# Attention with experts on one core: compact softmax denominators spread by a matmul, values copied by quarters, and a new order of scatters

## The diff under test

The denominators are gathered in 64 columns of bank 7: eight selections `vseg` put block `2j + half` of the queries on row `seg_no` of each head's eight rows. VectorE inverts these 64 columns (`invert`), GpSimd spreads them to 512 columns with zeros off the owning row (`spread_rec`), TensorE multiplies by `same_head`, which is one within a head (`spread_reciprocals`), and VectorE multiplies the result with the values (`scale`). The denominators are made in the next batch's quads 0 and 1, inverted in its quad 1 and scaled in its quad 3; the output projection and its addition come one batch later than before. Values are projected with 32 tokens of a block as weights, so that ScalarE copies them in four instructions instead of sixteen. The counts of the routing are made in bank 7 after the first scores of batch 1, `xn` is added to `x_sb` by ScalarE in the first batch (as a scale and a bias of `x`) and no longer by GpSimd, and three scatters come ahead of everything else of batch 1. Keys are projected a quad earlier and values a quad later. Declarations of buffers and semaphores are left out.

```diff
...
@@ -117,7 +122,10 @@
         pT_all = sb("pT", [P, NQ + 1, 2 * G * QB])
         q_now = sb("q_now", [P, S])
         ends_of_b = sb("ends_of_b", [P, 3, S])
-        rec, o_now, attnT = (ends_of_b[:, n] for n in range(3))
+        rec_wide, o_now, attnT = (ends_of_b[:, n] for n in range(3))
+        vseg_diag = vseg[:].rearrange("p a b -> p (a b)").rearrange("p (r y) -> p r y", r=DH)[:, :, 0:QB].rearrange(
+            "p r (c d) -> p r c d", c=4)[:, :, :, 0]
+        vseg_of = vseg[:].rearrange("p a b -> p (a b)")[:, 0:DH * QB].rearrange("p (r y) -> p r y", r=DH)
         flat_pT = pT_all[:].rearrange("p n c -> p (n c)")
         pT_of_quad = flat_pT[:, 0:NQ * 2 * G * QB].rearrange("p (j c) -> p j c", j=QUADS)
 
...
@@ -186,11 +194,12 @@
         y_rows = y_dram.rearrange("(b p n) d -> p b (n d)", b=B, p=P)
 
         TURN_BANK = (2, 6, 7, 6, 7, 6, 7, 6)
-        SENT_AT = ((4, 6),) + ((3, 6),) * 6
-        V_AT = ((), range(0, 1), range(1, 2), range(2, 4))
+        SENT_FIRST = 3
+        SENT_AT = ((2, 7),) * 5 + ((2, 6),) * 2
+        V_AT = ((), (), range(0, 2), range(2, 4))
         GPSIMD_SUMS = (3, 6)
         FIRST = RING - 2
-        OUT_AT, INVERT_AT, ADD_AT = 3, 1, 4
+        REC_AT, OUT_AT, INVERT_AT, SCALE_AT, ADD_AT = 1, 3, 0, 2, 4
         TURNS = (SLOT_TILES - 1 - FIRST) // RING
 
         def wait(engine, semaphore, count):
@@ -216,13 +225,13 @@
             y_of_b = y_in[b].rearrange("p (t c d) -> p t c d", t=TB, c=2)
             return x_sb[:, b * TB:(b + 1) * TB, :], y_of_b[:, :, 0], y_of_b[:, :, 1]
 
-        def v_part(n, c):
-
-            return ps[QB * n:QB * (n + 1), 0, :].rearrange("p (t g h d) -> p t g h d", t=TB, g=G, h=4)[:, :, :, c, :]
-
-        def v_diag(u, n, c):
-
-            return vbd[QB * c:QB * (c + 1), u].rearrange("p (t n) g d -> p t n g d", n=4)[:, :, n, :, DH * c:DH * (c + 1)]
+        def v_part(c):
+
+            return ps[QB * c:QB * (c + 1), 0, :].rearrange("p (a d) -> p a d", d=DH)
+
+        def v_diag(u, c):
+
+            return vbd[QB * c:QB * (c + 1), u].rearrange("p n g d -> p (n g) d")[:, :, DH * c:DH * (c + 1)]
 
         def s_banks(j):
 
@@ -375,15 +384,12 @@
                 nc.gpsimd.tensor_scalar(zrow[:, t, 0:D], xn[:, t, :], rstd[:, 1, t:t + 1], 1.0,
                                         ALU.mult, ALU.mult).then_inc(z_ready, 1)
 
-            def normalise(b):
-                gp.wait_ge(rec_sb, 2 * (b + 1))
-                gp.wait_ge(o_out, b + 1)
-                nc.gpsimd.tensor_tensor(attnT, o_now, rec, ALU.mult).then_inc(o_sb, 1)
-
-            def add_xn(b):
-
-                at = slice(b * TB, (b + 1) * TB)
-                nc.gpsimd.tensor_tensor(x_sb[:, at, :], x_sb[:, at, :], xn[:, at, :], ALU.add).then_inc(x_plus, 1)
+            def spread_rec(b):
+                gp.wait_ge(rec_few_sb, b + 1)
+                wait(gp, rec_ps, b)
+                nc.gpsimd.tensor_tensor(rec_wide.rearrange("p (r q) -> p r q", r=DH),
+                                        rec_few[:].unsqueeze(1).to_broadcast([P, DH, 2 * QB]),
+                                        seg[:].unsqueeze(2).to_broadcast([P, DH, 2 * QB]), ALU.mult).then_inc(rec_sb, 1)
 
             def scatter(first, last):
 
@@ -403,22 +409,28 @@
                                           zrow[:, t, :], None).then_inc(sent, 16)
 
             queries(1, 1)
-            for b in range(6):
-                add_xn(b)
-            rows_sent = 0
+            step(nc.gpsimd.memset(vseg[:], 0.0))
+            step(nc.gpsimd.tensor_copy(vseg_diag, vmask[:, :, 0].unsqueeze(1).to_broadcast([P, DH, 4])))
+            gp.sem_inc(segs, 1)
+            same = same_head[:].rearrange("p (b d) -> p b d", d=DH)
+            step(nc.gpsimd.memset(same_head[:], 1.0))
+            step(nc.gpsimd.affine_select(out=same, in_=same, compare_op=ALU.is_ge, fill=0.0, base=0,
+                             pattern=[[-DH, P // DH], [0, DH]], channel_multiplier=1))
+            step(nc.gpsimd.affine_select(out=same, in_=same, compare_op=ALU.is_ge, fill=0.0, base=DH - 1,
+                             pattern=[[DH, P // DH], [0, DH]], channel_multiplier=-1))
+            gp.sem_inc(heads, 1)
+            scatter(0, SENT_FIRST)
+            rows_sent = SENT_FIRST
             for b in range(1, B):
                 if b + 1 < B:
                     queries(b + 1, (b + 1) % 2)
-                if b == 1:
-                    for late in range(6, B):
-                        add_xn(late)
                 for part in range(2):
                     more = SENT_AT[b - 1][part]
                     scatter(rows_sent, rows_sent + more)
                     rows_sent += more
                     if part == 0:
-                        normalise(b - 1)
-            normalise(B - 1)
+                        spread_rec(b - 1)
+            spread_rec(B - 1)
 
             last_row = gp.to_reg(2 * TOKENS - 1)
 
@@ -460,12 +472,11 @@
                     nc.scalar.activation(kz[:, u, h, QB:QB + S], ps[:, bank, :], ACT.Identity,
                                          bias=kbias[:, h:h + 1], scale=kmask[:, h:h + 1]).then_inc(k_sb, 1)
 
-            def values(b, u, quadrants):
-                if quadrants:
+            def values(b, u, slots_of_head):
+                if slots_of_head:
                     act.wait_ge(v_ps, b + 1)
-                for n in quadrants:
-                    for c in range(4):
-                        nc.scalar.activation(v_diag(u, n, c), v_part(n, c), ACT.Copy).then_inc(v_sb, 1)
+                for c in slots_of_head:
+                    nc.scalar.activation(v_diag(u, c), v_part(c), ACT.Copy).then_inc(v_sb, 1)
 
             def deviations(n, t0, t1):
                 act.wait_ge(var_ready, n + 1)
@@ -505,6 +516,15 @@
                 wait(act, o_sb, b)
                 nc.scalar.activation(o_now, ps[:, 6, :], ACT.Copy).then_inc(o_out, 1)
 
+            def plus_xn(first, last):
+
+                act.wait_ge(mean_ready, 2)
+                act.wait_ge(xn_ready, EARLY)
+                act.wait_ge(xn_late, NT - EARLY)
+                for t in range(first, last):
+                    nc.scalar.activation(x_sb[:, t, :], x_sb[:, t, :], ACT.Identity, bias=offset[:, t:t + 1],
+                                         scale=rstd_up[:, t:t + 1]).then_inc(x_plus, 1)
+
             def first_sequence():
                 exponentials(0, 0)
                 turned_xn(4)
@@ -516,12 +536,14 @@
                 queries(1)
                 act.wait_ge(lg_d, 1)
                 nc.scalar.activation(R["e"], R["d"], ACT.Exp).then_inc(lg_e, 1)
+                keys(1, 1)
                 values(1, 1, range(0, 2))
                 act.wait_ge(m2_ready, 1)
                 nc.scalar.activation(r1["e2"][:], r1["m2"][:], ACT.Exp).then_inc(e2_ready, 1)
+                values(1, 1, range(2, 4))
+                plus_xn(0, 2 * TB)
                 exponentials(3, 3)
-                values(1, 1, range(2, 4))
-                keys(1, 1)
+                plus_xn(2 * TB, NT)
 
             def sequence(b, u, last):
                 for j in range(QUADS):
@@ -530,7 +552,7 @@
                         queries(b + 1)
                     if j == 1:
                         values_out(b - 1)
-                    if j == 2 and not last:
+                    if j == 1 and not last:
                         keys(b + 1, 1 - u)
                     if not last:
                         values(b + 1, 1 - u, V_AT[j])
...
@@ -706,7 +729,7 @@
             def expert_tiles():
 
                 v.wait_ge(counts_ready, 1)
-                nc.vector.tensor_copy(cnt[:], ps[:, 1, :].rearrange("p (a e t) -> p a e t", a=2, e=E)).then_inc(cnt_out, 1)
+                nc.vector.tensor_copy(cnt[:], ps[:, 7, :].rearrange("p (a e t) -> p a e t", a=2, e=E)).then_inc(cnt_out, 1)
                 v.wait_ge(cnt_out, 1)
                 link(nc.vector.tensor_tensor_scan(cum[:].rearrange(flat), carry[:].rearrange(flat),
                                                   cnt[:, 1].rearrange(flat), 0.0, ALU.mult, ALU.add))
@@ -730,6 +753,7 @@
                     link(nc.vector.tensor_reduce(r1["slf"][:], R["key"], AX.X, ALU.add))
                     link(nc.vector.tensor_copy(slot[:, c], r1["slf"][:]))
                 v.sem_inc(slots_ready, 1)
+                link(nc.vector.tensor_reduce(seg[:], ident[:].rearrange("p (b r) -> p r b", r=DH), AX.X, ALU.add))
 
             def maxima(k, j):
                 s = j % 2
@@ -747,44 +771,49 @@
                 v.wait_ge(p_sb, k + 1)
                 nc.vector.transpose(pT_of_quad[:, j], pexp[:, j % 2]).then_inc(pT_sb, 1)
 
-            def invert(b, half):
-                v.wait_ge((den_ps, o_ps)[half], b + 1)
-                wait(v, o_sb, b)
-                at = slice(half * S // 2, (half + 1) * S // 2)
-                nc.vector.reciprocal(rec[:, at], ps[:, 7, at]).then_inc(rec_sb, 1)
+            def invert(b):
+                v.wait_ge(o_ps, b + 1)
+                wait(v, rec_sb, b)
```

(153 more changed lines are left out.)

## What the kernel has to compute

```python
def reference(x, Wq, bq, Wk, bk, Wv, bv, Wo, bo, gamma, beta, Wg, bg, W1, b1, W2, b2):
    xn = _layernorm(x)
    x = x + attention(xn) + ffn(xn)
    return x

def attention(x):
    Q, K, V = (proj(Wq, bq), proj(Wk, bk), proj(Wv, bv))       # heads of 8
    scores = jnp.einsum('bhqd,bhkd->bhqk', Q, K) / scale
    allowed = (col <= row) & (row - col < 32)
    attn = jax.nn.softmax(jnp.where(allowed, scores, -jnp.inf), axis=-1)
    return jnp.einsum('bhqk,bhkd->bhqd', attn, V).merge_heads() @ Wo.T + bo

def ffn(x):
    xn = _layernorm(x) * gamma + beta
    logits = xn @ Wg.T + bg
    tp, ti = jax.lax.top_k(softmax(logits), 2)
    tp = tp / (sum(tp) + EPS_TOPK)
    w = sum(one_hot(ti, 8) * tp)
    h = gelu(einsum('td,efd->tef', xn, W1) + b1)
    return x + einsum('ted,te->td', einsum('tef,edf->ted', h, W2) + b2, w)
```

## The kernel as it stood

| what | us |
| --- | --- |
| time, median of 3 runs (lowest to highest) | 366.06 (365.55 to 369.06) |
| the profiled execution's own time | 364.29 |
| its span in the profile | 362.6 |
| busy in the span: PE, DVE, ACT, POOL | 276.7, 249.8, 247.9, 209.4 |
| maxima of batch 1, quad 0 start | 62.22 |
| maxima of batch 2, quad 0 start | 81.83 |
| maxima of quad 2 start, batches 2 to 7 | 89.71, 106.94, 124.17, 141.41, 158.64, 178.49 |
| GpSimd's first scatter starts | 71.67 |
| granted clock of TensorE, 100 to 160, 160 to 175, 175 to 190, 190 to 205 | 1.00, 0.89, 0.84, 0.81 |

### One profiled run, no edit

One profiled execution on the slowest core, in us unless ns is written; L12 is line 12 of the kernel. 1 busy time (PEld: TensorE's weight loads), 2 busy tenths in 40 slices (PEclk: granted clock), 3 DMA queues, 4 the chain that ended last, 5 costly groups with the idle time before them and its releaser, 6 DMA issues.

```text
span 362.6 us, 10357 instructions
## 1 busy us (share of the span) xinstructions
PE 276.7 (76%) x3354; PEld 232.8 (64%) x3355; DVE 249.8 (69%) x477; ACT 247.9 (68%) x823; POOL 209.4 (58%) x286
## 2 busy tenths in 40 slices
PE   0868608859796969786755799999999999999200
PEld 0458404546554646464534799999999999999100
DVE  5996899878989898989791654555545554454074
ACT  5378423887989898987541578888888788878200
POOL 6789950687686858777361345445554554545333
PEclk9999955989999999999697999999999999999855
DMA  7489912411111101135003022222222222221297
GB/s 201 122 155 184 166 28 56 179 44 40 32 40 37 42 22 40 46 72 239 31 29 76 21 53 63 73 73 64 66 68 71 62 65 68 73 59 45 53 408 241
DMA packets 34885, 31.82 MB, mean 88 GB/s; under 512 B 4750, under 2 KB 31249, under 8 KB 34598
## 3 DMA queue, kind: packets, MB, share of 16 engines
q1 hardware_dynamic: 26310, 20.84, 23.9%
q0 software_dynamic: 4320, 8.47, 6.9%
q10 hardware_dynamic: 4224, 2.10, 1.9%
HBM read 16.03 MB, written 15.81 MB: 88 GB/s over the span
## 4 chain that ended last, share of the span: by engine, by line
PE 51%; ACT 12%; DVE 12%; issue 9%; POOL 8%; DMA 5%; SPq 1%; DVEq 0%; POOLq 0%; ACTq 0%
PE ps L1081 18%; PE ps L1090 17%; ACT vbd L468 4%; ACT pexp L498 4%; PE ps L928 3%; POOL x_sb L386 3%; DVE negm L738 3%; POOL slot_rows L402 2%; PE ps L1062 2%; DMA vbd<-expert_rows 2%; DVE st L613 2%; PE ps L956 2%; DVE pT L748 2%; ACT kz L460 2%; PE ps L905 2%
## 5 line engine op out<-in xcount | busy, mean ns | idle before, releaser
L429 POOL DMA_INDIRECT expert_rows<-y,xg x71 | 69.2, 975 | 67.1 <-ACT y L560 64.5
L552 ACT ACTIVATE hT<-ps,w_now 128x128 f32<-128x128 f32 x284 | 81.0, 368 | 18.4 <-PE ps L1081 17.8
L1081 PE MATMUL ps<-xgT,w_now 128*128 128x128 f32 x568 | 77.2, 280 | 2.1 <-issue 1.8
L498 ACT ACTIVATE pexp<-ps,negm 128x64 f32<-128x64 f32 x256 | 55.9, 332 | 32.0 <-DVE negm L738 31.6
L1090 PE MATMUL ps<-w_sb,hT 128*128 x568 | 75.2, 275 | 0.5 <-DVE y_sum_b L816 0.5
L402 POOL DMA_INDIRECT slot_rows<-zrow,slot x64 | 62.4, 975 | 17.6 <-issue 17.3
L1081 PEld LDWEIGHTS ps<-xgT,w_now 128*128 128x128 f32 x568 | 70.3, 195 | 3.1 <-issue 2.0
L1090 PEld LDWEIGHTS ps<-w_sb,hT 128*128 128x128 f32 x568 | 69.1, 192 | 0.8 <-issue 0.7
L816 DVE TENSOR_TENSOR y_sum_b<-ps,b_all 128x128 f32<-128x128 f32 x71 | 20.7, 291 | 57.9 <-PE ps L1090 57.8
L738 DVE TENSOR_REDUCE negm<-ps 128x16 f32<-128x1024 f32 x32 | 38.3, 1196 | 12.5 <-PE ps L928 12.4
L560 ACT ACTIVATE y<-y_sum_b,xg 128x128 f32<-128x128 f32 x71 | 28.5, 402 | 18.3 <-DVE y_sum_b L816 18.3
(11 more groups left out here) (161 smaller groups left out, 361.0 us busy)
## 6 DMA issues: line engine op xcount, KB each, us to landing
slot_rows<-zeros SPq DMA_DIRECT2D x9, 520.0 KB, 12.9
xg<-slot_rows SPq DMA_DIRECT2D x71, 65.0 KB
w_sb<-in_w SPq DMA_DIRECT2D x1, 2064.0 KB
w_sb<-in_w SPq DMA_DIRECT2D x1, 2048.0 KB, 9.2
pT<-expert_rows SPq DMA_DIRECT2D x4, 512.0 KB, 5.0
vbd<-expert_rows SPq DMA_DIRECT2D x4, 512.0 KB, 7.8
out<-x_sb ACTq DMA_DIRECT2D x8, 256.0 KB, 5.1
expert_rows<-y,xg POOLq DMA_INDIRECT x71
```

What stands on the lines that cost most here:

```text
L429: gp.indirect_dma_start(y_dram, bass.IndirectOffsetOnAxis(ap=xg[:, n, D + 1:D + 2].bitcast(I32), axis=0), y[:, n % YRING, :], None, bounds ...
L498: ins = nc.scalar.activation(pexp[:, s, 64 * c:64 * c + 64], ps[:, 2 + 2 * s, 64 * c:64 * c + 64], ACT.Exp, bias=negm[:, s, c:c + 1])
L552: nc.scalar.activation(hT[:, r % 2, c], ps[:, r % 2, P * c:P * (c + 1)], ACT.Gelu, bias=w1_now[:, r % 2, DF + c:DF + c + 1]).then_inc(hT_s ...
L1081: ins = mm(ps[:, r % 2, P * c:P * (c + 1)], w1_now[:, r % 2, P * c:P * (c + 1)], xgT[:, r % 2, :], start=True, stop=True, skip_group_check ...
```

## Expected

No engine had much slack and their order set the time; TensorE would become tight. Gains of 3 us in steady batches, 2 in batch 1 and 3 in the tail sum to 8 us, giving 358 us, range 351 to 364.

## Measured

Faster: a run takes 4.1% less time than it did.

The changed kernel takes 351.46 us (350.06 to 353.18, 4 runs) against 366.12: a ratio of 0.9593 with a 95% interval of 0.9551 to 0.9634, or 14.7 us less. The profiled execution has a span of 348.3 us against 362.6.

The account below looks back on a forecast made before the run.

Parts of the forecast that it names:

- 3 us in the steady batches: Three steady attention batches: each falls from 17.2 to about 16.7 us, counted as 3 us over the steady batches.
- 2 us in batch 1: Batch 1: the later output projection no longer makes it wait for GpSimd's scatters and additions, 2 us.
- 3 us in the tail: End of attention: the last six scatters no longer wait behind a late reciprocal and normalisation, a gain of about 3 us.
- TensorE's own tail: End of attention: TensorE's remaining work, with one more output projection, limits the gain there to about 3 us.
- the tight engine: Steady batches: TensorE, at about 97% of today's period, then limits the batch to about 16.7 us.
- 2.4 us a batch: Steady batches: the extra TensorE work for spread, value projections and denominators, 2.4 us.
- the spread: TensorE in each batch: one added 512-column matmul that spreads reciprocals, 1.1 us.
- the value projection: TensorE in each batch: 128 short instructions at 21 ns, about 2.4 us with the bias against 1.4.
- the denominators: TensorE in each batch: same columns in more instructions, perhaps 0.3 us more.
- 2.2 us on VectorE: Each batch: two reciprocals of 1.72 us give way to 0.5 for 64 columns and 0.7 for the product, relieving 2.2 us.
- 1.7 us on ScalarE: Each batch: sixteen copies of 0.267 us become four of about 0.65, relieving 1.7 us.
- The way to the other side: Batches: non-overlapping short matmuls cost some 3 us more each, TensorE needs over 18, time 371 us; slower given 0.07.

## Review

### Why the prediction was right, and which terms it mis-sized

The prediction gave 358 us, 351 to 364, as a sum of 3 us in the steady batches, 2 us in batch 1 and 3 us in the tail. Measured were 351.5 us: 14.7 less than before, and inside the range by half a microsecond. The sum of 8 us is little over half of what came, so that the range held is in part luck. In the traces the start is shorter by 3.1 us, batch 1 by 2.4, batches 2 to 6 by 4.2 and the tail by 4.9, and the experts are longer by 0.4: 14.3 us in all. There is no single cause. The largest part, the tail, comes from the last six scatters, which no longer stand behind a late reciprocal and normalisation, and from a tail on TensorE that became 3.2 us shorter; the batches' part came with the new order together with cheaper denominators, while cheaper denominators alone gave a steady batch nothing; the start's part is GpSimd's additions taken out of VectorE's way and a long reciprocal that is gone.

**The tail: the right mechanism, too small.** It was forecast that the last scatters, freed from a late reciprocal and normalisation, would give way to TensorE's own tail after 3 us. That happened: the last scatter starts 14.6 us after the first maxima of batch 7 instead of 21.4, and the last chain of attention ends on TensorE. The term was 4.9 us. Two lines of TensorE before, the last denominators and the first rows of the experts:

```profile
189.99 1.91 PE L956 MATMUL ps<-pT,vmask 128*32 128x256 f32 x16
195.31 0.33 PE L1062 MATMUL ps<-ident,xg 128*128 128x128 f32 x1 [3.41 <-DMA xg<-slot_rows]
```

TensorE's tail, which was taken for the limit, ended attention before at 191.9 us and stood 3.4 us for rows; that wait could be read in the trace of before. What was mis-sized is that tail itself: it was to grow by an output projection, and it ends 19.0 us after the first maxima of batch 7 instead of 22.2, with the first expert matmul 2.6 us behind it instead of 4.3. With only the last six scatters moved ahead of the last normalisation in the kernel before, its tail fell from 26.5 to 21.2 us and its time by 1.45% (0.5 to 2.4%), while the maxima of batch 7 came closer together by only 0.7 us. So the scatters alone are enough for a gain of this size, but not all of it is their wait: the clock was granted at 0.79 in the tail before and at 0.92 in both of these kernels, and how much of the tail that makes was not separated.

**The start: a term that was missing.** Nothing was forecast ahead of batch 1. Before, GpSimd adds `xn` to six batches from 41.86 to 50.38 us, just while VectorE chooses the experts. Lines of GpSimd and VectorE before:

```profile
41.86 8.52 POOL L386 TENSOR_TENSOR x_sb<-x_sb,xn 128x512 f32<-128x512 f32 x6
45.08 2.22 DVE L691 TENSOR_TENSOR ohb<-w_sb 128x256 bf16<-128x256 f32 x1
```

Lines of VectorE after:

```profile
43.23 1.27 DVE L714 TENSOR_TENSOR ohb<-w_sb 128x256 bf16<-128x256 f32 x1
47.52 0.19 DVE L721 SCALAR_TENSOR_TENSOR s_den<-s_s,s_e 128x32 f32<-128x32 f32 x1 [2.99 <-ACT s_e L542]
```

Six of VectorE's operations in that stretch take 1.37, 0.91, 2.22, 0.63, 1.17 and 0.81 us, and 0.45, 0.43, 1.27, 0.19, 0.18 and 0.19 after the change: 4.4 us on the path to the slots. The prediction saw these additions only as GpSimd's time. With `xn` put back on GpSimd, in the changed kernel, the 32-column operation again takes 1.19 us and batch 1 starts 3.0 us later, 1.7 of it by such operations; the first three of the six keep their short times there, because the additions start later than before, so their part is read from the two traces only. A further 1.25 us comes from the first reciprocal, which no longer stands ahead of batch 1: from its start to the maxima it took 1.68 us, and the reduction in its place takes 0.42. Some 3.0 us of this were given back: VectorE waits that long for an exponential of ScalarE, which stands behind copies of values from a value projection that TensorE issues haltingly. With the old value projection in the changed kernel the way to batch 1 is 2.9 us shorter.

**The batches: TensorE did become the tight engine, at a smaller price than forecast.** The forecast had TensorE pay 2.4 us a batch and the batch fall from 17.2 to 16.7. Two of its figures don't come out of its rows: 128 instructions at 21 ns are 2.7 us without the bias, not 2.4 with it, and 13.02 us busy of 15 are 14.9 of 17.2, so that 2.4 us more would be 101% of the period and not 97%; the 97% and the 16.7 us fit the 14.25 us that TensorE is busy in a whole batch. Paid were 1.1 to 1.4: the spread took 0.86 us, not 1.1; the value projection 0.32 + 1.23 = 1.55 us, not 2.4, against 1.41 before; the denominators 0.89 to 1.05 us for each half of the work instead of 0.86. The term that was mis-sized most is the value projection: a matmul of 32 columns was priced like one of 64, at 21 ns, and 384 of them were busy for 4.4 us, 11 ns each. Where nothing interrupts TensorE, in batches 4 and 5, the batch takes 15.45 and 16.03 us with TensorE busy for 97 and 98%. In batches 2, 3 and 6 it stands once for 0.9, 0.9 and 1.4 us, waiting for nothing that the profile shows (an issue wait), and they take 16.81, 16.63 and 18.70; batch 6 also has the map of the experts on VectorE, busy for 15.5 us there instead of 13.8.

**VectorE's relief alone does not shorten a batch.** The forecast counted 2.2 us on VectorE and 1.7 us on ScalarE as if the shorter list of work gave the shorter batch. With reciprocals of 32 columns instead of 256 in the kernel before, VectorE had 2.7 us less to do in a batch, and a steady batch took 17.24 us as it had (the kernel's time fell by 1.5%, at places that the trace doesn't show clearly): ScalarE's loop through copies of values, query projection and scores set it. With the values by quarters, copied in four pieces instead of sixteen, alone the kernel was 1.8% slower, batches 18.2 to 18.6 us. With both and the old order, batches still took 17.1 to 17.3. In the new order with cheap denominators but the old copies, batches 3 to 5 took 16.4 to 16.8, with no issue wait in them. So, with cheap denominators and the old copies in both, 0.4 to 0.8 us a batch come from the new order, on ScalarE's loop, and it is in that order only that the quarters gained, another 0.6 to 1.0 us in batches 4 and 5. Over the whole kernel no gain of the quarters is shown: with the old values put back into the change, it took 0.9598 of the time before instead of 0.9593, with an interval of 3 us either way. The new order without the cheaper denominators was not run. How much of a batch the old order costs with both reliefs, and how much the issue waits there, stays open; no kernel without those waits and with the values by quarters was run.

**Batch 1** went as forecast: 2.4 us against 2. TensorE's longest wait for a normalisation, 2.7 us before, is gone with the output projection one batch later. Five kernels in the old order take 19.6 to 20.8 us for this batch, three in the new order 16.0 to 17.3. The 16.0 us are with `xn` added by GpSimd again: in the changed kernel ScalarE's additions of 9.35 us stand ahead of the batch's first exponentials, and the batch is 1.2 us longer than without them, which the forecast did not count.

**The way to the other side** (short matmuls that do not overlap, 3 us more a batch) did not come about in the steady price, but a relative of it did: the changed kernel's short value matmuls wait, for nothing that the profile shows, 3.3 us ahead of batch 1 and 2.3 us in two later batches.

### What to carry to other kernels

Before counting a relief on one engine as time, look for the next loop behind it: when three engines are each busy for over 80% of a period, taking 2.7 us from one of them moved nothing until the order of the work changed too. Work on GpSimd that is off the critical path can still slow VectorE's operations that are on it, so its place is a term of the sum, not only its length. A stage that starts when the last of many small transfers has landed should not have those transfers queued behind a late dependence on the same engine; moving six scatters ahead of one normalisation took 5 us off a 26 us tail in the trace, part of it by a higher clock.

### What the runs showed of the hardware that was not expected

Short VectorE operations took up to six times as long while GpSimd added two tensors: 1.17 us instead of 0.18 for one operation on 32 columns. It hit operations with two inputs and that scalar one; a reduction (0.42 us) and a reciprocal (0.35 us) in the same stretch kept their time. The Trainium skill says so in "GPSIMD Engine Reference", Specifications: GpSimd shares its SBUF interfaces with VectorE, and there is contention with VectorE's instructions in a two-port performance mode or with two SBUF inputs. The traces agree for operations with two inputs, and give the size; that the scalar operation ran in such a mode is not shown by them. Not every operation is hit alike: one with two inputs of 32 columns took 0.63 us in the kernel before, 0.25 with `xn` put back on GpSimd, and 0.19 without the additions.

A run of 128 short matmul instructions, each with its weight load, stopped now and then for 0.2 to 4.8 us without a releaser. The queue that brings instructions moved more in the changed kernel, as section 3 of its page and then of the page before shows (packets, MB, share):

```profile
q8 instruction: 33, 0.54, 0.7%
```

```profile
q8 instruction: 19, 0.31, 0.4%
```

TensorE has 5122 matmuls in the profile instead of 3354, and as many weight loads: 3536 instructions more go with 14 packets of 16 KB more, about 250 for each. The packets' times in the trace point the same way. In the changed kernel four of them end at 44.10, 86.07, 103.12 and 151.59 us, and waits of TensorE end at 45.55, 87.31, 104.56 and 152.89. In the four kernels with short value matmuls, the longest wait of the first value projection and all twelve waits within later ones end 1.2 to 1.7 us after such a packet has ended. That makes a wait for the program itself likely; no kernel that differs in this alone was run. The waits stand inside the short value matmuls in the four kernels that have them, in the old order and in the new, and never inside the value projection of the four that project with 16 instructions. Single waits of this kind, 0.9 to 1.8 us, stand at other places too, at a line of scores in the kernel before and ahead of the experts in the changed one; not all of those follow a packet.

A lower clock can follow such a wait, which then costs more than its length. With `xn` back on GpSimd, a wait of 1.5 us in batch 2 was followed by 6.9 us at a granted clock of 0.52, and the batch took 20.26 us instead of 16.81. In the changed kernel the waits of 0.9 and 1.4 us in batches 2, 3 and 6 were not followed by a lower clock: it stayed at 1.00.
